# Windowed attention layers: value products with the values stationary in column halves, and sums taken from the exponentials

### What is the reference?

```python
qkv = h @ wqkv
q, k, v = jnp.split(qkv, 3, axis=-1)
q, k, v = (to_heads(q), to_heads(k), to_heads(v))
q = l2norm(q) * qs
k = l2norm(k) * ksc
q, k = rotary_xpos(q, k)
# local_attention: window w looks at windows w-1 and w
sim = jnp.einsum('bhwid,bhwjd->bhwij', bq, bk)
sim = jnp.where(mask, -jnp.finfo(sim.dtype).max, sim)
attn = jax.nn.softmax(sim, axis=-1)
out = jnp.einsum('bhwij,bhwjd->bhwid', attn, bv)
o = out.transpose(0, 2, 1, 3).reshape(b, n, INNER)
x = x + o @ wo
```

### Which lines change?

The values become the stationary operand (64 columns of one head, placed at the lower or upper half of the array's columns) and the turned exponentials the moving one (128 columns). The result comes out already turned, `[head pair x 64, token]`, in one bank instead of two, so the turn of the output goes. The sums come from `accum_out` of the exponentials; VectorE takes their reciprocals, ScalarE spreads them over 64 columns per head, TensorE turns that, ScalarE copies it out, and VectorE multiplies the result by it. ScalarE makes the high part and GpSimd the low part. The lists of stages of all five engines are arranged anew; TensorE's is shown, the others are left out. The pipeline is one step shorter on TensorE (the deepest lag is 4 instead of 5).

```diff
-        "pe": [("down", 1, -5), ("scores", 1, -2), ("scores2", 1, -2), ("turn_p", 0, -2), ("turn_p2", 0, -2),
-               ("project_k", 0, -1), ("up", 2, -4), ("turn_p", 1, -2), ("project_q", 0, -1), ("up", 3, -4), ("values", 0, -2),
-               ("turn_p2", 1, -2), ("project_k", 1, -1), ("values", 1, -2), ("turn_o", 0, -2), ("project_q", 1, -1),
-               ("project_v", 0, -1), ("up", 4, -4), ("turn_o", 1, -2), ("turn_qk", 0, -1), ("project_v", 1, -1),
-               ("bias", 0, -1), ("turn_h", 0, 0), ("up", 5, -4), ("turn_f", 0, -3), ("turn_h", 1, 0), ("out", 1, -2),
-               ("scores", 0, -1), ("turn_qk", 1, -1), ("scores2", 0, -1), ("out", 0, -2), ("up", 0, -3), ("up", 1, -3),
-               ("down", 0, -4)],
...
+        "pe": [("up", 2, -4), ("turn_p", 1, -2), ("project_q", 0, -1), ("up", 3, -4), ("project_k", 1, -1),
+               ("turn_p2", 1, -2), ("bias", 0, -1), ("values", 0, -2), ("values", 1, -2), ("turn_r", 1, -2),
+               ("turn_r", 0, -2), ("up", 4, -4), ("project_q", 1, -1), ("project_v", 1, -1), ("project_v", 0, -1),
+               ("turn_qk", 0, -1), ("turn_h", 0, 0), ("up", 5, -4), ("turn_h", 1, 0), ("turn_f", 0, -3), ("out", 1, -2),
+               ("scores", 0, -1), ("scores2", 0, -1), ("turn_qk", 1, -1), ("down", 0, -4), ("up", 0, -3), ("up", 1, -3),
+               ("out", 0, -2), ("scores", 1, -1), ("scores2", 1, -1), ("turn_p", 0, -1), ("project_k", 0, 0),
+               ("down", 1, -4), ("turn_p2", 0, -1)],
...
@@ -971,6 +973,8 @@
 
         m, j = n // 2, n % 2
         return 2 * (2 * (m // 2) + j) + m % 2
+
+    slot_of = {head_at(n): n for n in range(B_HEADS)}
 
     with ExitStack() as ctx:
         def sb(n, shape, dt=F32):
@@ -1021,14 +1025,15 @@
         qT_lo = [sb(f"qT_lo{b}", [P, pairs, P], F32R) for b in both]
         kT_hi = [sb(f"kT_hi{b}", [P, pairs, 2 * P], F32R) for b in both]
         kT_lo = [sb(f"kT_lo{b}", [P, pairs, 2 * P], F32R) for b in both]
-        v_now = [sb(f"v_now{b}", [P, B_HEADS, B_HD + 1]) for b in both]
-        v_prev = [sb(f"v_prev{b}", [P, B_HEADS, B_HD + 1]) for b in both]
+        v_now = [sb(f"v_now{b}", [P, B_HEADS, B_HD]) for b in both]
+        v_prev = [sb(f"v_prev{b}", [P, B_HEADS, B_HD]) for b in both]
         probs = [sb(f"probs{b}", [P, B_HEADS, 2 * P]) for b in both]
         top = [sb(f"top{b}", [P, B_HEADS]) for b in both]
         neg_top = [sb(f"neg_top{b}", [P, B_HEADS]) for b in both]
         pT = [sb(f"pT{b}", [P, 2 * B_HEADS, P]) for b in both]
+        row_sum = [sb(f"row_sum{b}", [P, B_HEADS]) for b in both]
         r_sum = [sb(f"r_sum{b}", [P, B_HEADS]) for b in both]
-        o_n = [sb(f"o_n{b}", [P, B_INNER]) for b in both]
+        oT = [sb(f"oT{b}", [P, pairs, P]) for b in both]
         oT_hi = [sb(f"oT_hi{b}", [P, pairs, P], F32R) for b in both]
         oT_lo = [sb(f"oT_lo{b}", [P, pairs, P], F32R) for b in both]
         y1 = [sb(f"y1{b}", [P, D]) for b in both]
@@ -1053,13 +1058,14 @@
 
         jobs = {"turn_h": ["h"], "project_k": ["k"], "project_q": ["q"], "project_v": ["v"], "turn_qk": ["kT", "qT"],
                 "scores": ["s0", "s1"], "scores2": ["s2", "s3"], "turn_p": ["p0", "p1"], "turn_p2": ["p2", "p3"],
-                "values": ["o0", "o1"], "turn_o": ["oT"], "out": ["wo"]}
+                "turn_r": ["r"], "values": ["o"], "out": ["wo"]}
         jobs.update(turn_f=["f"], up=["w"], down=["y"], bias=["bias"])
         ring = Ring(sem, psum, f"{name}_ring", range(8), [(t, (job, b)) for stage, t, b in turns(order["pe"], steps)
                                                           if stage in jobs and (stage != "bias" or t == 0)
                                                           for job in jobs[stage]])
         consts_ready, rope_loaded, rope_ready = (sem(f"{name}_{n}") for n in ("consts_ready", "rope_loaded", "rope_ready"))
-        o_hi_ready = each("o_hi_ready")
+        r_sum_ready, r_wide_ready, o_ready, o_hi_ready, o_lo_ready = (
+            each(n) for n in ("r_sum_ready", "r_wide_ready", "o_ready", "o_hi_ready", "o_lo_ready"))
         h_loaded, res_loaded, h_hi_ready = (each(n) for n in ("h_loaded", "res_loaded", "h_hi_ready"))
         sq_ready, squares_ready, r_ready, turned = (
             [each(f"{n}_{of}") for of in "qk"] for n in ("sq_ready", "squares_ready", "r_ready", "turned"))
...
@@ -1285,6 +1290,10 @@
                 r, s, p = normed(b, 0)
                 pool.tensor_tensor(r, s, p, ALU.pow).then_inc(r_ready[0][b], 1)
 
+            def turn_o(t, b):
+                pool.wait_ge(o_hi_ready[b], t + 1)
+                pool.tensor_tensor(oT_lo[b][:], oT[b][:], oT_hi[b][:].bitcast(F32), ALU.subtract).then_inc(o_lo_ready[b], 1)
+
...
@@ -1355,12 +1364,13 @@
                    .then_inc(q_hi_ready[b], 1)
 
             def exps(t, b, heads):
+                act.wait_ge(r_sum_ready[b], t)
                 for n in heads:
                     if n % 2 == 0:
                         act.wait_ge(top_ready[b], t * 4 + n // 2 + 1)
                     h = head_at(n)
                     ins = act.activation(probs[b][:, n, :], probs[b][:, n, :], ACT.Exp, bias=neg_top[b][:, n:n + 1],
-                                         scale=r_norm[b][:, h:h + 1])
+                                         scale=r_norm[b][:, h:h + 1], accum_out=row_sum[b][:, n:n + 1])
                     if n % 2:
                         ins.then_inc(p_ready[b], 1)
 
@@ -1377,11 +1387,21 @@
                                              ring.out(t, (f"p{m}", b), 512).rearrange("p (i q) -> p i q", i=4), ACT.Copy),
                               (f"p{m}", b))
 
+            def spread_r(t, b):
+                act.wait_ge(r_sum_ready[b], t + 1)
+                act.wait_ge(o_lo_ready[b], t)
+                act.activation(oT[b][:].rearrange("p c (j d) -> p (c j) d", j=2), r_sum[b][:, :, None].broadcast_to([P, B_HEADS, B_HD]), ACT.Copy)\
+                   .then_inc(r_wide_ready[b], 1)
+
+            def turn_r(t, b):
+                ring.wait_full(act, t, ("r", b))
+                ring.read(t, act.activation(oT[b][:], ring.out(t, ("r", b), 512).rearrange("p (c q) -> p c q", c=pairs), ACT.Copy),
+                          ("r", b))
+
             def turn_o(t, b):
-                ring.wait_full(act, t, ("oT", b))
+                act.wait_ge(o_ready[b], t + 1)
                 ring.wait_last_full(act, t, ("wo", b))
-                act.activation(oT_hi[b][:], ring.out(t, ("oT", b), 512).rearrange("p (c q) -> p c q", c=pairs), ACT.Copy)\
-                   .then_inc(o_hi_ready[b], 1)
+                act.activation(oT_hi[b][:], oT[b][:], ACT.Copy).then_inc(o_hi_ready[b], 1)
 
...
@@ -1504,21 +1524,19 @@
                     ring.read(t, dve.tensor_copy(pT[b][:, 4 * m:4 * m + 4, :],
                                               ring.out(t, (f"p{m}", b), 512).rearrange("p (i q) -> p i q", i=4)), (f"p{m}", b))
 
+            def turn_r(t, b):
+                dve.wait_ge(p_ready[b], 4 * t + 4)
+                dve.wait_ge(r_wide_ready[b], t)
+                dve.reciprocal(r_sum[b][:].rearrange("p (n j m) -> p n m j", n=2, j=2),
+                               row_sum[b][:].rearrange("p (n m j) -> p n m j", n=2, m=2)).then_inc(r_sum_ready[b], 1)
+
             def values(t, b):
-                ring.wait_last_full(dve, t, ("oT", b))
-                for n in range(2):
-                    ring.wait_full(dve, t, (f"o{n}", b))
-                    o = ring.out(t, (f"o{n}", b), 4 * (B_HD + 1)).rearrange("p (m j d) -> p m j d", m=2, d=B_HD + 1)
-                    r = r_sum[b][:, 4 * n:4 * n + 4].rearrange("p (m j) -> p m j", m=2)
-                    own.link(dve.reciprocal(r[:, :, :, None], o[:, :, :, B_HD:B_HD + 1]))
-                    out = o_n[b][:, 256 * n:256 * n + 256].rearrange("p (j m d) -> p m j d", j=2, m=2)
-                    ring.read(t, dve.tensor_tensor(out, o[:, :, :, 0:B_HD],
-                                                r[:, :, :, None].broadcast_to([P, 2, 2, B_HD]), ALU.mult), (f"o{n}", b))
-
-            def turn_o(t, b):
-                dve.wait_ge(o_hi_ready[b], t + 1)
-                ring.read(t, dve.tensor_tensor(oT_lo[b][:], ring.out(t, ("oT", b), 512).rearrange("p (c q) -> p c q", c=pairs),
-                                            oT_hi[b][:].bitcast(F32), ALU.subtract), ("oT", b))
+                ring.wait_full(dve, t, ("o", b))
+                ring.wait_drained(dve, t, ("r", b))
+                ring.read(t, dve.tensor_tensor(oT[b][:], ring.out(t, ("o", b), 512).rearrange("p (c q) -> p c q", c=pairs),
+                                               oT[b][:], ALU.mult), ("o", b))
+                ring.wait_drained(dve, t, ("o", b))
+                dve.sem_inc(o_ready[b], 1)
 
             def out(t, b):
                 ring.wait_full(dve, t, ("wo", b))
...
@@ -1613,7 +1631,7 @@
                 ring.written(t, ins, ("h", b))
 
             def project(t, b, job, n):
-                if t == NT and b == 0:
+                if t == NT:
```

(87 more changed lines are left out.)

### What did one profiled run look like?

How to read it: one execution, slowest core, us unless ns; L and a number is a source line. 1 busy time by engine, 2 the same in 40 slices (tenths; PEclk the granted TensorE clock), 3 DMA queues, 4 the chain that set the end, 5 groups by cost and what they waited for, 6 DMA issues and landing times. The chain is left out here.

```text
span 2695.2 us, 57058 instructions
## 1 busy us (share of the span) xinstructions
PE 2580.1 (96%) x20386; PEld 2360.3 (88%) x20386; DVE 2038.1 (76%) x6162; ACT 1513.0 (56%) x3098; POOL 1013.1 (38%) x905
## 2 busy tenths in 40 slices
PE   7999999979999999999999999999959999899997
PEld 6999999968999999999899999999847887778886
DVE  6899998858888888888888888888557556755554
ACT  4788887746676675666667566676435212541111
POOL 3232232234424424344352433424035434533342
PEclk8999999979999999999999999999969999999999
DMA  2011221122222222223322222222332112221111
GB/s 81 20 35 40 91 66 51 34 74 89 70 84 76 89 76 73 88 92 102 100 86 80 72 91 70 85 80 66 95 130 79 51 39 82 78 80 32 32 32 40
DMA packets 223614, 190.59 MB, mean 71 GB/s; under 512 B 22372, under 2 KB 205800, under 8 KB 222312
## 3 DMA queue, kind: packets, MB, share of 16 engines
q1 hardware_dynamic: 204616, 177.30, 20.8%
q10 hardware_dynamic: 18720, 9.64, 1.3%
HBM read 91.13 MB, written 44.04 MB: 50 GB/s over the span
## 5 line engine op out<-in xcount | busy, mean ns | idle before, releaser
L1272 POOL TENSOR_TENSOR b_sb_r_norm<-b_sb_squares,b_sb_power 128x8 f32<-128x8 f32 x64 | 105.1, 1642 | 667.6 <-DVE b_sb_squares L1440 667.6
L1362 ACT ACTIVATE b_sb_probs<-b_sb_probs,b_sb_neg_top,b_sb_r_norm 128x256 f32<-128x256 f32 x512 | 262.6, 590 | 47.1 <-DVE b_sb_neg_top L1490 46.3
L2138 ACT ACTIVATE c_kern_hi<-c_kern 128x512 fp32r<-128x512 f32 x128 | 81.0, 632 | 364.9 <-DVE c_kern L2260 364.9
L2041 POOL TENSOR_TENSOR c_kern_lo<-c_kern,c_kern_hi 128x512 fp32r<-128x512 f32 x128 | 172.0, 1345 | 292.0 <-ACT c_kern_hi L2138 292.0
L39 PE MATMUL psum<-b_sb_fT_lo,b_sb_w_hi 128*128 128x256 f32 x768 | 219.8, 286 | 1.4 <-DVE b_sb_fT_lo L1548 1.4
L40 PE MATMUL psum<-b_sb_fT_hi,b_sb_w_lo 128*128 128x256 f32 x768 | 216.5, 282 | 0.0
L41 PE MATMUL psum<-b_sb_fT_hi,b_sb_w_hi 128*128 128x256 f32 x768 | 216.5, 282 | 0.0
L1483 DVE CUSTOM_DVE_ANT_0 b_sb_probs<-psum,b_sb_mask 128x256 f32<-128x256 f32 x512 | 195.3, 419 | 17.9 <-PE psum L1653 17.5
L39 PE MATMUL psum<-c_kern_lo,c_v_hi 128*128 128x512 f32 x512 | 204.3, 399 | 0.0
L41 PE MATMUL psum<-c_kern_hi,c_v_hi 128*128 128x512 f32 x512 | 200.5, 392 | 0.0
L40 PE MATMUL psum<-c_kern_hi,c_v_lo 128*128 128x512 f32 x512 | 200.5, 392 | 0.0
(11 more groups left out here) (308 smaller groups left out, 8826.8 us busy)
## 6 DMA issues: line engine op xcount, KB each, us to landing
b_sb_v_prev<-b_sb_v_now SPq DMA_DIRECT2D x64, 260.0 KB, 2.3
b_sb_kT_hi<-b_sb_kT_hi SPq DMA_DIRECT2D x64, 256.0 KB, 2.7
b_sb_kT_lo<-b_sb_kT_lo SPq DMA_DIRECT2D x64, 256.0 KB, 3.0
Y<-b_sb_y SPq DMA_DIRECT2D x128, 128.0 KB, 2.2
b_sb_res<-Y SPq DMA_DIRECT2D x64, 128.0 KB, 2.1
b_sb_x_f<-Y SPq DMA_DIRECT2D x128, 64.0 KB, 2.3
b_sb_res_f<-Y SPq DMA_DIRECT2D x64, 128.0 KB, 2.3
U<-c_u_out SPq DMA_DIRECT2D x16, 512.0 KB, 4.4
```

The costliest lines, as they stand in the source:

```text
L1272: pool.tensor_tensor(r, s, p, ALU.pow).then_inc(r_ready[1][b], 1)
L1362: ins = act.activation(probs[b][:, n, :], probs[b][:, n, :], ACT.Exp, bias=neg_top[b][:, n:n + 1], scale=r_norm[b][:, h:h + 1])
L2041: pool.tensor_tensor(kern_lo[i % RING][:], kern[i % RING][:], kern_hi[i % RING][:].bitcast(F32), ALU.subtract)\
L2138: act.activation(kern_hi[i % RING][:], kern[i % RING][:], ACT.Copy).then_inc(hi_ready, 1)
```

### What were the times without the change?

| | |
|---|---|
| median of three executions | 2699.27 us |
| span of the profiled execution | 2695.2 us |
| TensorE busy | 2580.1 us, 96% |
| TensorE weight loads busy | 2360.3 us, 88% |
| VectorE busy | 2038.1 us, 76% |
| ScalarE busy | 1513.0 us, 56% |
| GpSimd busy | 1013.1 us, 38% |

### What did the forecast say?

The prediction took TensorE to bound the kernel: value products saving 1.7 us in each of 64 tiles make 110 us, of which it took off 105 us, giving 2594 us, range 2560 to 2665.

### What happened to the run time?

Change in run time: -2.9%.

The changed kernel takes 2619.84 us (median of four executions, 2618.61 to 2623.03), the kernel before 2699.65 us on the same chip. The ratio is 0.9712, 95% interval 0.9696 to 0.9729: 79.8 us or 2.9% faster. The profiled execution took 2619.7 us and has a span (from its first instruction to its last) of 2617.9 us.

The account below looks back on a forecast made before the run.

Parts of the forecast that it names:

- TensorE sets the pace of the middle layers: From 1400 to 1800 us: TensorE busy all 400 us at full clock, VectorE 334 us, ScalarE 258 us.
- a product alone costs 0.22 us in the new form too, and two column halves overlap as two row halves do: Value products: 16 per tile run as 8 pairs, about 1.8 us instead of 3.51 us.
- The forecast of 110 us for TensorE's work: Value products on TensorE: 1.7 us saved for each of 64 tiles, 110 us in all.
- the turned sums cost TensorE what the turned output did: TensorE's turns: those of the sums replace those of the output one for one.
- VectorE is relieved by 1 us per tile, ScalarE loaded with 2 us: VectorE loses a 0.68 us split and merges two scalings; ScalarE gains two wide copies and sums, perhaps 2 us.
- what TensorE saves comes off the time almost one for one: Whole kernel: TensorE's saving shortens the time almost fully until VectorE comes near; 105 us taken off.
- The 5 us taken off: Whole kernel: 110 us saved on TensorE was forecast, but only 105 us taken off the time.
- the new order of the stages enters the prediction only as a source of new waits: Stage lists: the range, up to 2665 us, leaves room above for new waits in the new order.
- The forecast way to the other side: Value products stay at 3.5 us per tile and the longer chain stalls TensorE: about 2730 us; chance of slower 0.07.

Follow-up runs that it names:

- A second placing: Changed kernel with the lists of before and new stages put in, second batch entry's turn of sums, copy and scaling moved directly behind the first's: 2815.5 us, ratio 1.0452.

### Why the forecast direction was right and the gain a quarter smaller

**The cause of the gain is the running side by side of the two column halves.** The value products took 225.0 us of TensorE's time before and 117.7 us after, by the starts of their records. When all products of the changed kernel were written to the lower half, so that none could run beside another, they took 228.1 us and the kernel 2705.7 us against 2619.8 us, 1.0041 (1.0025 to 1.0057) of the kernel before. In that run the second head of each pair overwrites the first, and the four products of a pair come head by head; nothing else differs. Nothing of the gain was left. The narrower stationary operand (weight loads of 137 ns against 192 ns) gave 0.003 us per record (0.109 against 0.112 us to the next) and nothing in the end; the same run shows that.

**Step: TensorE sets the pace of the middle layers.** Right for the kernel before: from 1400 to 1800 us it was busy for 400 of 400 us. In the changed kernel it is for 397.6 of 400 us, but no longer sets the pace alone, as the step that missed shows below.

**Step: a product alone costs 0.22 us in the new form too, and two column halves overlap as two row halves do.** Right. Alone 0.218 us (in the run with all products in the lower half), in pairs 0.22 us per pair, 1.75 us per tile against 3.51. For row halves the prediction gave only the pace of a pair, 0.12 us; single products of the same 256 columns begin 0.12 us apart as well, so the comparison holds. The forecast of 110 us for TensorE's work was met with 107 us. The Trainium skill, "TensorE: Matmul & The Clock Gate", Part 3 on packing small matmuls, gives 2.38 times for three column tiles of 32; the trace here agrees in kind, with 225.0 / 117.7 = 1.91 times for two halves of 64.

**Step: the turned sums cost TensorE what the turned output did.** Right in the products themselves: eight records at 0.109 us, as before. Behind them came a wait of about 0.5 us, in 28 of 32 steps, that hadn't been there.

**Step: VectorE is relieved by 1 us per tile, ScalarE loaded with 2 us.** Right. VectorE had 2 x 0.18 + 2 x 0.43 + 0.68 = 1.9 us and has 0.20 + 0.68 = 0.88 us. ScalarE did 258.3 us per 400 us at 42.0 us per step, 27.1 us per step, and does 312.1 us at 39.0 us per step, 30.4 us: 1.7 us more per tile.

**Step: what TensorE saves comes off the time almost one for one. This is the step that missed.** The forecast took off 105 of 110 us; of 107 us saved in work, 76 us came out of the middle layers in the two profiled executions, and 80 us out of the kernel by the medians. The 5 us taken off had no term behind them. By the starts in the two traces:

- In the steady steps, 42.0 us became 39.0 us where the saved work is 107.3 / 32 = 3.35 us. The lost 0.35 us per step make 11 us. TensorE now waits about 0.5 us behind the turned sums for a bank that VectorE drains.
- At the change of layers, where the second layer's weights are split, the steps were 7 us over their steady length before and 16 us after: 9 us lost.
- At the two ends the way from the first matmul to the first value product and from the last value product to the end grew by about 4 us each: 8 us lost.

These make 28 of the 31 us that are missing in the middle layers; of the last 3 us, 2 lie in two longer steps early in the first layer.

The first two losses, 20 us, appear only when TensorE's own work is short enough for the other engines to hold it back. With all value products in one half, and so 110 us more work on TensorE, the steady step was 42.0 us again, no wait stood behind the turned sums, and the change of layers took 7 us over the steady length, as before the change; the time rose by 86 us only. The third loss stayed in that run (the two ends were 7 us longer than before the change), so it doesn't come from TensorE's pace; that it is the longer chain behind the exponentials is likely, but no run shows it.

No single stage was found that holds the steady step. With the gated product moved one place earlier on VectorE the wait turned up at another bank (30 waits for the rotated keys), the steady step stayed at 39.0 us and the kernel took 2629.9 us, 10 us more. Without the sums beside the exponentials, the distance between two exponentials fell back by 93 ns, yet the kernel took 2613.7 us, within the uncertainty of the changed kernel's 2619.8 us: steps of 38.3 us in part of the first layer and 4 us less at the change of layers were set against steps of 39.5 us in the second, in which TensorE waited for VectorE ahead of the scores. VectorE is busy for 343 of 400 us, and 13 us of its idle time in 380 us are waits for ScalarE's gates. So VectorE, with ScalarE ahead of it, holds TensorE back at single places of the step though neither is full. How the loss divides between the two, and whether another order would remove it, stays open.

**Step: the new order of the stages enters the prediction only as a source of new waits.** Too little. With the lists of before, and the new stages put where the old ones stood, the kernel took 2775.0 us, more than the 2695.5 us of the kernel before beside it, though the products were as cheap; TensorE waited 79 us for the scaling on VectorE, and its granted clock was 0.97 from 1410 to 1790 us instead of 1.00. A second placing took 2815.5 us. The overlapping products make the gain of 80 us; against these two placings, the new lists keep the longer chain (sum, reciprocal, spreading, turn, copy, scaling, two splits) from taking it back. By themselves they bring nothing: the run with all products in one half has them and isn't faster than the kernel before. How much they are worth against the best placing of the new stages in the old lists stays open.

**The forecast way to the other side** (halves one after the other and half a microsecond of stalls per tile, 2730 us) didn't come about; the run that forced the halves apart took 2705.7 us, without these stalls: TensorE was busy for all of the 380 us from 1410 to 1790 us.

### What carries over to other kernels?

When a stationary operand is at most 64 columns wide and TensorE is the limit, put neighbouring products into different column halves and alternate them: here two took the time of one, 1.91 times over all. Alternate strictly, since with the halves in two blocks of eight only about a third of the overlap was left (191.7 us of value products, between 117.7 and 228.1) and 57 of the 80 us were lost. Don't count on the whole saving when a second engine is well loaded: here, with VectorE busy for 334 of 400 us before the change, 107 us less work gave 80 us. Arrange the order of work again, as a longer chain holds its PSUM bank longer; here, with the new stages put into the old order, all of the gain and 75 us more were lost. Moving the stage behind the one regular wait gained nothing, as the wait went to another bank.

### What did the runs show of the hardware that wasn't expected?

- TensorE begins products of the other column half ahead of their place in the program. With eight products of the lower half and then eight of the upper half, the first record of the upper half starts 6 ns behind a record of the lower half that comes two products earlier in the program, and 0.21 us ahead of the product in between (which record is of which half follows from the order of the operands). Four records of each half run in pairs at each crossing, between the two tiles of a step too. The Trainium skill, "TensorE: Matmul & The Clock Gate", Part 3 on packing small matmuls, states that matmuls start and end strictly in program order; the starts in this trace differ from that, and the measurement decides here.
- A sum beside an exponential of 128x256 costs ScalarE 93 ns in the distance to the next (493 to 586 ns), though its read is recorded with 194 ns. Without the sum the distance was 493 ns again.
